# A CIN and top-network kernel on 8 cores: one-tile first units, an interleaved fold, an early low part of W1, and W1 transferred chunk by chunk in rows of 512 bytes

**Profiler page.** The page is one execution under the profiler, slowest core; times in us unless marked ns, Lnnn a source line. Parts: engine busy times, 40 slices in busy tenths (PEclk is TensorE's granted clock), DMA queues, the critical chain, the costliest instruction groups (busy, mean ns, idle before and its releaser), DMA issues.

```text
span 107.8 us, 1696 instructions; the slowest of 8 cores (106.2 to 107.8 us)
## 1 busy us (share of the span) xinstructions
PE 96.7 (90%) x503; PEld 78.7 (73%) x503; DVE 80.3 (74%) x232; ACT 64.9 (60%) x212; POOL 70.6 (65%) x52
## 2 busy tenths in 40 slices
PE   4999688684698999996999998999999999999993
PEld 3788456553486788874898876889868888888891
DVE  3004559995998597999999995699998999784111
ACT  4003336187479397599754989974299796773120
POOL 0477728808987998998798385785805949984000
DMA  1796269800000000000000129000000000000000
GB/s 26 107 262 183 8 192 246 348 5 0 0 12 6 3 3 3 3 0 3 9 0 0 6 83 324 0 0 6 0 6 0 0 0 0 0 0 6 0 0 0
DMA packets 3389, 4.99 MB, mean 46 GB/s; under 512 B 1123, under 2 KB 2211, under 8 KB 3380
## 3 DMA queue, kind: packets, MB, share of 16 engines
q1 hardware_dynamic: 2740, 4.72, 15.0%
q0 software_dynamic: 640, 0.17, 2.3%
HBM read 4.88 MB, written 0.00 MB: 45 GB/s over the span
## 4 chain that ended last, share of the span: by engine, by line
PE 48%; POOL 12%; DVE 12%; ACT 10%; DMA 9%; issue 6%; DVEq 0%; ACTq 0%
POOL gathered L363 8%; ACT scaled L684 7%; DMA gathered<-table,row_idx 6%; PE y_banks_S L516 6%; PE y_banks_V L516 5%; PE y_banks_S L517 5%; PE y_banks_S L521 5%; PE y_banks_V L517 5%; PE y_banks_V L521 5%; PE x_bank L466 5%; POOL w_lo L291 4%; DVE sums L841 3%; DVE pair_lo L769 3%; DMA idx_in<-idx 3%; PE turn_bank L436 2%
## 5 line engine op out<-in xcount | busy, mean ns | idle before, releaser
L684 ACT ACTIVATE scaled<-y_banks_S,x 128x128 f32<-128x128 f32 x168 | 46.5, 427 | 10.9 <-PE y_banks_S L521 9.9
L841 DVE SCALAR_TENSOR_TENSOR sums<-y_banks_V,x,sums 128x128 f32<-128x128 f32 x125 | 34.5, 342 | 1.3 <-PE y_banks_V L521 1.2
L363 POOL DMA_INDIRECT gathered<-table,row_idx x20 | 21.2, 1058 | 5.3 <-issue 4.3
L387 POOL TENSOR_TENSOR pool_sum<-scaled 128x1024 f32<-128x1024 f32 (+1 forms) x8 | 18.1, 2261 | 8.8 <-ACT scaled L684 8.6
L516 PE MATMUL y_banks_S<-w_hi,x_hi 128*128 128x512 f32 (+1 forms) x43 | 17.8, 413 | 0.6 <-ACT scaled L684 0.6
L517 PE MATMUL y_banks_S<-w_lo,x_hi 128*128 128x512 f32 (+1 forms) x43 | 16.9, 394 | 0.0
L521 PE MATMUL y_banks_S<-w_hi,x_lo 128*128 128x512 f32 (+1 forms) x43 | 16.9, 393 | 0.0
L387 POOL TENSOR_TENSOR pool_sum<-pool_sum,scaled 128x512 f32<-128x512 f32 (+1 forms) x8 | 13.7, 1708 | 3.9 <-ACT scaled L684 3.2
L516 PE MATMUL y_banks_V<-w_hi,x_hi 128*128 128x512 f32 (+1 forms) x37 | 15.2, 412 | 0.9 <-DVE sums L841 0.9
L570 PE MATMUL x_bank<-warm 128*128 128x512 f32 x48 | 13.3, 435 | 1.5 <-DVE warm L845 1.5
L517 PE MATMUL y_banks_V<-w_lo,x_hi 128*128 128x512 f32 (+1 forms) x37 | 14.2, 384 | 0.0
(11 more groups left out here) (75 smaller groups left out, 129.8 us busy)
## 6 DMA issues: line engine op xcount, KB each, us to landing
w_f<-w_t SPq DMA_DIRECT2D x4, 512.0 KB, 7.8
wt<-w_top SPq DMA_DIRECT2D x2, 512.0 KB
w_sum<-w_a SPq DMA_DIRECT2D x1, 448.0 KB, 5.5
w_other<-w_b SPq DMA_DIRECT2D x1, 448.0 KB, 6.4
w_f<-w_t SPq DMA_DIRECT2D x1, 448.0 KB, 7.6
gathered<-table,row_idx POOLq DMA_INDIRECT x20, 2.9
ident_f<-ident SPq DMA_DIRECT2D x1, 64.0 KB, 2.7
b_rows<-b SPq DMA_DIRECT2D x1, 64.0 KB, 7.0
```

Of the source, the lines that this page charges most:

```text
L363: nc.gpsimd.indirect_dma_start(out=gathered[:, n, :], out_offset=None, in_=table, in_offset=bass.IndirectOffsetOnAxis(ap=row_idx[:, n:n + ...
L387: nc.gpsimd.tensor_tensor(to, one, other, ALU.add).then_inc(pool_step, 1)
L684: last = nc.scalar.activation(to[:, f * S:(f + 1) * S], y_bank["S"][n % RING["S"]][:, f * S:(f + 1) * S], ACT.Copy, scale=x0[:, t, first + ...
L841: nc.vector.scalar_tensor_tensor(out=acc, in0=y, scalar=x, in1=b2_rows[:] if start else acc, op0=ALU.mult, op1=ALU.add).then_inc(acc_done, 1)
```

**Timings so far.**

- time, median of 3 runs: 109.53 us (109.35 to 109.89)
- profiled execution, its own time: 109.61 us
- its span (slowest core, core 4): 107.8 us (the cores: 106.2 to 107.8)
- granted TensorE clock: 1.000 on every core
- busy: PE, DVE, ACT, POOL: 96.7, 80.3, 64.9, 70.6 us
- chain that ended last, by engine: PE 48%, POOL 12%, DVE 12%, ACT 10%, DMA 9%, issue 6%
- last sum_last matmul to the end of the span: 101.17 to 107.8 us

**Reference program.**

```python
e = jnp.stack([tbl_f[ids[:, f]] for f in range(39)], axis=1)      # 512 x 39 x 16, gathered
def cin(x0, xk, W, b):                                            # x0, xk: b m d, b h d
    return relu(einsum('bhd,bmd,shm->bsd', xk, x0, W) + b[None, :, None])
x1 = cin(e, e, W1, b1)        # W1 128 x 39 x 39
x2 = cin(e, x1, W2, b2)       # W2 128 x 128 x 39
z = concatenate([x1.sum(-1), x2.sum(-1)], axis=-1)                # 512 x 256
h = concatenate([z, dense_ctx], axis=1)
h = relu(h @ W_top1 + b_top1)
h = relu(h @ W_top2 + b_top2)
y = h @ W_top3
```

**Modification.** Units are now {0}, {1}, {2, 3}, {4, 5}, {6, 7} instead of four pairs. Layer 1 of a one-tile unit works on 128 columns instead of 256, and there are five layer-1 passes of 19 matmuls instead of four. x1's high and low parts have a buffer for each tile. The six parts that a fold sums lie beside each other in memory, which the last two accumulations of VectorE and the last addition of GpSimd write with a stride. The low part of W1 is formed before tile 0's fields are placed. W1's two halves lie in DRAM by chunk, so that a row of 512 bytes is read for each chunk and partition, where a row of 3,584 bytes held a partition's 7 chunks. W2's chunk 1 waits for tile 0's rows and chunks 2 to 4 for tile 1's. The placing tables and `OWNERS` are new, and the tail has fewer fillers and a rearranged early top layer.

```diff
+MAX_UNIT = 2
+UNIT_COLS = MAX_UNIT * P
+UNITS = [range(0, 1), range(1, 2), range(2, 4), range(4, 6), range(6, 8)]
-HELD_FROM = 1
-POOL_FIRST = [("rows", 0), ("rows", 1), ("rows", 2), ("products", 1), ("w2", 0), ("rows", 3),
+W2_AFTER = {1: 0, 2: 1}
+POOL_FIRST = [("rows", 0), ("rows", 1), ("rows", 2), ("rows", 3),
               ("w2", 3), ("w2", 4), ("rows", 4)]
-W2_LOW_AT = {1: 0, 2: 0}
-W2_HIGH_AT = {3: 1, 4: 1}
+W2_LOW_AT = {0: -2, 1: 0, 2: 0}
+W2_HIGH_AT = {0: -2, 1: -2, 2: -1, 3: 0, 4: 3}
-PREPARED_AT = {2: {"x0": [-1], "product": [-1], "turn": [0, 2], "high": [1, 3], "low": [0, 0]}, 3: {"x0": [1], "product": [1], "turn": [7, 13], "high": [7, 10], "low": [3, 10]}, 4: ...
-LAYER1_AT = {1: [9, 14, 15, 16, 16], 2: [31, 31, 34, 35, 36], 3: [47, 50, 51, 51, 54]}
+LAST_TOTAL = 4
+BEFORE, SPLIT = -1, -2
+PREPARED_AT = {1: {"x0": [-2], "product": [-2], "turn": [-1, 1], "high": [0, 1], "low": [0, 0]}, 2: {"x0": [-2], "product": [-1], "turn": [5, 7], "high": [6, 7], "low": [4, 5]}, 3: {"x0": [3], "product": [6], "turn": [12, 14], "high": [10, 12], "low": [6, 11]}, 4: ...
+LAYER1_AT = {1: [3, 4], 2: [15, 15, 15], 3: [33, 34, 35], 4: [52, 56, 57]}
...
-WARM_SUM, WARM_H1, WARM_H2 = 3, 2, 2
+H1_FIRST, H1_AFTER = [2], [3]
+WARM_SUM, WARM_H1, WARM_H2 = 1, 1, 2
...
-        sums = [sb(f"sums{i}", [P, LAST_BANKS.stop, S]) for i in range(2)]
+        accs = [sb(f"accs{i}", [P, V_SUMS, S]) for i in range(2)]
+        sums = [sb(f"sums{i}", [P, S, TOTAL.stop]) for i in range(2)]
...
-            sp.dma_start(w1_sum[:], w1_a).then_inc(w1_in, 16)
-            sp.dma_start(w1_other[:], w1_b).then_inc(w1_in, 16)
+            sp.dma_start(w1_sum[:], w1_a.rearrange("c p s -> p c s")).then_inc(w1_in, 16)
+            sp.dma_start(w1_other[:], w1_b.rearrange("c p s -> p c s")).then_inc(w1_in, 16)
...
             for c in range(W2_CHUNKS):
-                if c == HELD_FROM:
-                    sp.wait_ge(rows_in[0], 16 * BLOCK_ROWS)
+                if c in W2_AFTER:
+                    sp.wait_ge(rows_in[W2_AFTER[c]], 16 * BLOCK_ROWS)
...
-                add(total, pool_sum[:, 0], pool_sum[:, 1])
+                add(total, halves[0], halves[1])
...
+            def passes_of(u):
+                cols = cols_of[u]
+                hi_passes = [(w1_hi[:, c, :], pair_hi[:, c, cols]) for c in range(FULL_CHUNKS)]
...
-                    last = nc.tensor.matmul(x1_bank[:, 0:UNIT_COLS], weights, pairs,
+                    last = nc.tensor.matmul(x1_bank[:, 0:width_of(u)], weights, pairs,
...
-            h1_early(1)
+            for i in H1_FIRST:
+                h1_early(i)
             sum_last()
+            for i in H1_AFTER:
+                h1_early(i)
...
             nc.scalar.activation(w1_hi[:], w1_sum[:], ACT.Copy).then_inc(w1_hi_done, 1)
-            split_w2(0)
+            prepare(SPLIT)
             pairs_high(0, 0)
             pairs_high(0, 1)
-            pairs_high(1, 0)
-            pairs_high(1, 1)
-            split_w2(1)
             x1_high(0)
-            split_w2(2)
+            prepare(BEFORE)
...
-                nc.vector.tensor_reduce(x2_sum[t % 2][:], sums[t % 2][:, 0:TOTAL.stop, :].rearrange("p a s -> p s a"),
-                                        AX.X, ALU.add).then_inc(fold_step, 1)
+                nc.vector.tensor_reduce(x2_sum[t % 2][:], sums[t % 2][:], AX.X, ALU.add).then_inc(fold_step, 1)
...
+            dve.wait_ge(w1_hi_done, 1)
+            nc.vector.tensor_tensor(w1_hi[LO_HI, REST_CHUNK, :], w1_sum[LO_HI, REST_CHUNK, :],
+                                    w1_hi[LO_HI, REST_CHUNK, :].bitcast(F32), ALU.subtract).then_inc(w1_lo_done, 1)
+            nc.vector.tensor_tensor(w1_lo[:], w1_sum[:, 0:FULL_CHUNKS, :],
+                                    w1_hi[:, 0:FULL_CHUNKS, :].bitcast(F32), ALU.subtract).then_inc(w1_lo_done, 1)
             place_rest(0)
             place_x0(0)
             multiply_pairs(0)
-
-            dve.wait_ge(w1_hi_done, 1)
...
-            place_x0(1)
-            multiply_pairs(1)
-
+            prepare(SPLIT)
             pairs_low(0, 0)
             pairs_low(0, 1)
-            pairs_low(1, 0)
-            pairs_low(1, 1)
             prepare(BEFORE)
             split_x1(0)
...
-    dram("w1_a", w1_a)
-    dram("w1_b", w1_b)
+    dram("w1_a", np.ascontiguousarray(w1_a.transpose(1, 0, 2)))
+    dram("w1_b", np.ascontiguousarray(w1_b.transpose(1, 0, 2)))
```

More of the change, by code:

```diff
@@ L73 @@
 BANK = FIELDS_IN_BANK * S
-OWNERS = ["VVVSVSSSSV", "SSVVSSVVVS", "SVSSVSVSSV", "SVVSVSSVSS", "SSSVSSVVVS", "VVSVVSSSSV", "SSVVVVSSSV", "VVSSVVSSVS"]
+OWNERS = ["VVSVVVSSSS", "VVSVSSSVVS", "VSSVSSVSVV", "SSSSVVSSVV", "VSVSSSVSSV", "SVSSVSVVSS", "VVSSSVSVSV", "SSVVSVSVVS"]
 LAST_IN_FOLD = 1
@@ L98 @@
-BEFORE = -1
-PREPARED_AT = {2: {"x0": [-1], "product": [-1], "turn": [0, 2], "high": [1, 3], "low": [0, 0]}, 3: {"x0": [1], "product": [1], "turn": [7, 13], "high": [7, 10], "low": [3, 10]}, 4: {"x0": [8], "product": [16], "turn": [17, 21], "high": [19, 22], "low": [17, 19]}, 5: {"x0": [19], "product": [23], "turn": [26, 30], "high": [27, 29], "low": [26, 29]}, 6: {"x0": [30], "product": [34], "turn": [36, 41], "high": [36, 39], "low": [36, 43]}, 7: {"x0": [40], "product": [43], "turn": [43, 48], "high": [42, 48], "low": [44, 50]}}
@@ L101 @@
-LAYER1_AT = {1: [9, 14, 15, 16, 16], 2: [31, 31, 34, 35, 36], 3: [47, 50, 51, 51, 54]}
[L102 to L110, removed]
+LAST_TOTAL = 4
+BEFORE, SPLIT = -1, -2
+PREPARED_AT = {1: {"x0": [-2], "product": [-2], "turn": [-1, 1], "high": [0, 1], "low": [0, 0]}, 2: {"x0": [-2], "product": [-1], "turn": [5, 7], "high": [6, 7], "low": [4, 5]}, 3: {"x0": [3], "product": [6], "turn": [12, 14], "high": [10, 12], "low": [6, 11]}, 4: {"x0": [8], "product": [14], "turn": [21, 24], "high": [20, 24], "low": [19, 24]}, 5: {"x0": [24], "product": [25], "turn": [27, 29], "high": [27, 30], "low": [26, 29]}, 6: {"x0": [32], "product": [32], "turn": [36, 41], "high": [34, 40], "low": [36, 40]}, 7: {"x0": [38], "product": [41], "turn": [47, 49], "high": [45, 47], "low": [42, 48]}}
@@ L112 @@
+LAYER1_AT = {1: [3, 4], 2: [15, 15, 15], 3: [33, 34, 35], 4: [52, 56, 57]}
+X1_AT = {1: 5, 2: 13, 3: 35, 4: 54}
+X1_LO_AT = {1: 2, 2: 16, 3: 38, 4: 57}
+X1_COPY_AT = {0: 0, 1: 7, 2: 24, 3: 38, 4: 61}
+P1_AT = [9, 31, 44, 53, 69]
+FOLD_AT = [18, 33, 40, 43, 58, 69, 74]
+RELU_AT = [26, 43, 45, 59, 61, 70, 75]
+SUM_AT = [28, 48, 50, 64, 72, 77, 78]
+H1_AT = 79
+H1_FIRST, H1_AFTER = [2], [3]
 WARM_UP, WARM_ON, WARM_L1 = 39, 6, 3
-WARM_SUM, WARM_H1, WARM_H2 = 3, 2, 2
+WARM_SUM, WARM_H1, WARM_H2 = 1, 1, 2
@@ L132, in build @@
     TILES = B // TILE_ROWS
-    UNITS = TILES // TILES_IN_UNIT
     GROUPS = TILES // TILES_IN_GROUP
@@ L145, in build @@
     banks_of = {o: [owner[t].count(o) for t in range(TILES)] for o in "VS"}
-    steps_of = [banks_of["S"][t] - 1 - LAST_IN_FOLD if t == LAST else 3 for t in range(TILES)]
+    steps_of = [banks_of["S"][t] - 1 - LAST_IN_FOLD + (LAST_TOTAL < FIELDS_IN_BANK) if t == LAST else 3
+                for t in range(TILES)]
+    unit_of = [u for u, tiles in enumerate(UNITS) for _ in tiles]
+    cols_of = [slice(tiles.start % MAX_UNIT * P, (tiles.start % MAX_UNIT + len(tiles)) * P) for tiles in UNITS]
     def banks_until(o, t):
@@ L203, in build @@
         x1 = [sb(f"x1_{i}", [S, UNIT_COLS]) for i in range(2)]
-        x1_hi = [sb(f"x1_hi{i}", [S, UNIT_COLS], F32R) for i in range(2)]
-        x1_lo = [sb(f"x1_lo{i}", [S, UNIT_COLS], F32R) for i in range(2)]
+        x1_hi = sb("x1_hi", [S, TILES * P], F32R)
+        x1_lo = sb("x1_lo", [S, TILES * P], F32R)
         scaled = [sb(f"scaled{i}", [P, max(banks_of["S"]), BANK]) for i in range(2)]
         pool_sum = sb("pool_sum", [P, 3, BANK])
-        sums = [sb(f"sums{i}", [P, LAST_BANKS.stop, S]) for i in range(2)]
+        accs = [sb(f"accs{i}", [P, V_SUMS, S]) for i in range(2)]
+        sums = [sb(f"sums{i}", [P, S, TOTAL.stop]) for i in range(2)]
+        last_ends = sb("last_ends", [P, FIELDS_IN_BANK, S])
+        last_total = sb("last_total", [P, LAST_TOTAL, S])
         x2_sum = [sb(f"x2_sum{i}", [P, S]) for i in range(2)]
@@ L318, in tile_cols, with unit_cols, width_of, sum_slot @@
         def tile_cols(t):
-            k = t % TILES_IN_UNIT
+            k = t % MAX_UNIT
             return slice(k * P, (k + 1) * P)
+        def unit_cols(u):
+            return slice(UNITS[u].start * P, UNITS[u].stop * P)
+        def width_of(u):
+            return len(UNITS[u]) * P
+        def sum_slot(t, i):
+            return sums[t % 2][:, :, i]
         block = ctx.enter_context(nc.Block())
@@ L377, in _ @@
                     gather_tile(n)
-                elif step == "products":
-                    pool.wait_ge(product_done, (n + 1) * PRODUCTS)
                 else:
@@ L391, in _ @@
                 bank = scaled[t % 2]
-                total = sums[t % 2][:, TOTAL, :].rearrange("p a s -> p (a s)")
+                total = sums[t % 2][:, :, TOTAL].rearrange("p s a -> p a s")
```

(93 more changed lines are left out.)

8 lines of the change are left out of this document (removed).

**Forecast.** From about 30 to 99 us TensorE was taken to bound the kernel, before that a chain over W1, gathers and VectorE. Start -1.0, steady part +0.3, tail -0.5 summed to -1.2 us: 108.3 us, between 105.6 and 111.3.

**After the run.** Slower: a run takes 4.4% more time than it did.

The changed kernel took 114.34 us (median of 4 runs, 113.69 to 115.11), the kernel before 109.5 us: ratio 1.0439, 95% interval 1.0367 to 1.0511. It is slower by 4.8 us, outside the forecast range of 105.6 to 111.3 us. In some executions one half of the chip's cores ran longer at a lower clock; ratios and intervals leave these executions out, medians do not.

The account below looks back on a forecast made before the run.

Parts of the forecast that it names:

- 1.7 us as gained at the start: Start: with a one-tile unit, tile 1's low pieces and W1's low-part subtraction leave unit 0's high-to-low stretch; estimated 1.7 us gained.
- the waits on VectorE to shrink: Steady part: TensorE's waits on VectorE outside 22 to 30 us should shrink with the contiguous fold; within the -3.5 us credit.
- 3.5 us for idle time filled and shorter waits on VectorE: Steady part: unit 1's passes fill TensorE's 2.9 us idle from 22 to 30 us, and VectorE waits shrink: -3.5 us.
- -1.0 was forecast: Start, chain over W1, gathers and VectorE: 1.7 us gained, W1 perhaps 0.7 us later, net -1.0 us.
- 0.7 us was expected on the path: Start: W1 in seven times as many, shorter rows arrives perhaps 0.7 us later, straight on the chain.
- forecast 3.0 us for unit 1: Steady part: unit 1's 19 passes of 128 columns move into it, costing 1.1 to 4.7 us, taken as 3.0.
- The bound by plain fp32 products: Steady part: upper cost of a 128-column pass, 0.25 us, taken from plain fp32 products of 128 columns.
- the steady part: TensorE's work after the start: unit 1's passes 3.0, tile 1's turning 0.8, idle time and waits -3.5; sum +0.3 us.
- The slow case: Whole kernel: passes at the full 0.25 us, W1 rows 2 us late, idle time not filled: about 111.5 us.
- The tail: forecast -0.5 us: Tail: two of three filler products go, another goes later, half the early top-layer work moves behind the last sum: -0.5 us.

**Why the prediction was wrong.**

The forecast was 108.3 us, a gain of 1.2; measured were 114.34 us against 109.5. The main cause is where the new tables place three pieces of work, and neither the one-tile units nor the short W1 rows: tile 3's products run against GpSimd's additions, and two pieces that wait for late transfers, W2's second chunk and tile 2's fields, stand ahead of tile 0's. With tile 3's products one slot earlier the kernel took 112.31 us; with W2's second chunk also rounded behind tile 0's high pieces, 109.49 us; with tile 2's fields placed later as well, 109.40 us, ratio 0.9994 (0.9956 to 1.0031) to the kernel before. Two steps of the prediction failed. It took 1.7 us as gained at the start, and the start lost 1.9 us in the mean of the cores; and it took the waits on VectorE to shrink, and TensorE stood 2.3 to 2.5 us on every core behind products that were held up.

**The products beside GpSimd's additions: 2.0 us, not in the sum.** The prediction counted TensorE's work between 30 and 99 us and credited 3.5 us for idle time filled and shorter waits on VectorE. In the changed kernel VectorE forms tile 3's products, which read two operands from SBUF, just as GpSimd adds tile 0's banks. They take 4.5 us instead of 1.2, and TensorE stands 2.44 us before the low piece behind them. One slot earlier they took 1.2 us and the time fell from 114.34 to 112.31 us. The clearest sign is one execution of the changed kernel with W1 in its old long rows, in which the addition came 0.49 us after the products' start on one core and was itself held up (2.91 instead of 2.39 us); that core ended at 105.1 us. On another core with nearly the same x1 time the products were held up, and the core ended at 109.0 us. Which of the two is held up was not settled by the recorded starts: on other cores and in other executions, with 0.45, 0.47 and 0.50 us between them, it was the products. This agrees with the Trainium skill, page "SBUF — State Buffer", section "SBUF: two separate sides", which calls the port pair that VectorE and GpSimd share an exclusive lock, held for a whole instruction, that a VectorE instruction with two SBUF inputs also takes against a GpSimd instruction that reads SBUF.

**The start: +1.9 us in the mean where -1.0 was forecast.** The prediction named both waits, ScalarE's for W2's second chunk and VectorE's preparation of tiles 1 and 2 ahead of tile 0's low pieces, and still took 1.7 us as gained; it never set an arrival time beside them. On the slowest core ScalarE waited 3.79 us for the chunk and got it at 17.0 us, VectorE waited 3.69 us for tile 2's rows and got them at 20.1 us, and x1's high part came at 24.36 us instead of 21.93. The trace of before had shown the second chunk being rounded at 16.4 to 18.1 us, behind tile 0's and tile 1's pieces, and tile 2's fields placed only at 19.1 to 20.8 us, where their arrival mattered little. Taking the chunk out of the way brought the time from 112.31 to 109.49 us by the medians of four executions each (1.5 us by the ratios to the kernel before); with tile 2's fields placed later too, the two steps together are worth 2.9 us by either measure. How they share the 2.9 us stays open. In the profiled execution of the changed kernel the rows set the late cores apart: x1 came at 24.4 us in the mean on the four cores where they came at 19.7 to 21.1 us, and at 21.1 us on the others. But they had come by 17.3 us on every core of the profiled execution without the chunk's wait, and no run removed the rows' wait alone without making another. No run put the old order of the W2 transfers and the gathers back either.

**The clock made both dearer.** On the slowest core TensorE waited 2.40 us until 15.0 us, 1.79 us until 22.7 us and 2.44 us until 42.05 us, and behind each wait it was granted 0.50 of its clock for a while: the lower of two levels, 1.2 instead of 2.4 GHz. At the start six low passes of unit 0 took 1.43 us, where the same six of unit 1 took 0.83 at full clock; behind the held-up products 19 passes of 256 columns took 3.77 us, where 19 at 0.12 would take 2.3 (an estimate). The sum of idle time does not tell the kernels apart: from 14 to 22 us TensorE was idle for 2.1 us in the changed kernel, at a granted clock of 0.79, and for 2.0 us in the kernel before, at 1.00; but on the slowest core of the kernel before no single wait of TensorE between 11 and 30 us was longer than 1.53 us. The kernel before kept 1.00 throughout; with the products and the chunk moved five of eight cores did too. The clock's price was not measured by itself: it is part of what each moved piece gave back.

**The short W1 rows: 0.7 us was expected on the path.** The rows did come late, W1's sum by 1.0 us in the mean. In the kernel before they alone cost 0.84% (0.38% to 1.29%), 110.61 against 109.26 us, and moved x1 by 1.4 us. In the changed kernel their cost was not seen: with W1 in long rows again it took 114.71 us (113.43 to 115.70), and x1 came at 22.7 instead of 22.8 us, since the waits for the chunk and the rows ended later than W1's chain. So this term had about the right size for one kernel and the wrong place in the other.

**The one-tile passes: forecast 3.0 us for unit 1, measured 2.0.** At 128 columns a pass took 0.106 us, at 256 columns 0.12: half the columns save a tenth. The Trainium skill, page "TensorE: Matmul & The Clock Gate", section "Back-to-back issue gap", gives about 81 ns for matmuls of 128 columns in a stream with weight loads, where its formula for a single one gives about 56 ns; the trace too shows much more than half of the 256-column time, 106 ns. The bound by plain fp32 products, 0.25 us, was far too high. Without the hold-up of the products, everything behind the first x1 took 85.1 us in the mean instead of 86.1 before, and that in each of the three kernels that had the products one slot earlier, with x1 at 23.5, 21.1 and 20.9 us. So this half of the forecast was sound, and there the new order does gain about 1 us, where the steady part and the tail together were forecast to gain 0.2. TensorE did fill the stretch from 22 to 30 us.

**The slow case was added up wrongly.** The prediction put the kernel at about 111.5 us if the passes cost their full bound, the W1 rows came 2 us late and the idle time stayed unfilled. These three are, by its own terms, 1.7, 1.3 and 2.9 us over the forecast, about 114.2 us together. That this is near the measured time is chance: none of the three came to pass.

**The tail: forecast -0.5 us.** The last tile is summed by 18 matmuls. From their start to the end of the span went from 8.8 to 8.7 us; between the last sum's end and the next top-layer product were 0.70 us before (three fillers) and 0.97 us after (a block of the early top layer that was moved there, and one filler). The fillers had gone and the moved block took their time.

**What to carry to other kernels.**

Before crediting an earlier start, put beside every wait that moves forward the time at which what it waits for arrives in the trace. An engine works its instructions in order, so a wait delays all that stands behind it: here ScalarE stood 3.79 us before a transfer with tile 0's pieces ready. List the VectorE instructions with two SBUF operands and the GpSimd instructions that run at the same time; here a shift of one slot turned a 4.5 us group into 1.2 us, and by chance a single core escaped it. When a change has many parts, restore single table entries: here three of them held the whole loss, and two of them most of it. Add up the slow case from the same terms as the forecast, and look at the mean of the cores beside the slowest, since a gain can hide in a wider spread.

**What the runs showed that was not expected.**

- The low part of W1 (128x768, two SBUF operands) took 1.76 us before and 0.96 us after. Before, it overlapped GpSimd's 2.12 us subtraction for W2; after, it overlapped none. So the kernel before seems to have paid a hold-up of 0.8 us too; no run moved this instruction alone.
- The fold over 768 contiguous elements took 0.94 us instead of 1.54 us with the same elements at a stride of 128; VectorE's accumulations that write with a stride of 6 elements took 0.45 us instead of 0.34 us (14 of them), and GpSimd's total did not change (1.29 and 1.30 us). That is 4.2 us of VectorE saved and 1.5 us spent.
- The cost of a delay depends on what lies behind it. The same short rows moved x1 by 1.4 us in one order of work and by 0.1 us in the other.
- With the three pieces of work moved, the mean span of the eight cores was 105.8 us instead of 106.8, and the slowest core's time was that of the kernel before: the cores lay 2 to 6 us apart instead of 0.8 to 2.7.
